# Moving the state update of a four-layer scan kernel off VectorE: TensorE adds the old state, ScalarE copies, GpSimd adds one tile of three itself

**Trace summary.** The page is one execution under the profiler, slowest core; times in us unless marked ns, Lnnn a source line. Parts: engine busy times, 40 slices in busy tenths (PEclk is TensorE's granted clock), DMA queues, the critical chain, the costliest instruction groups (busy, mean ns, idle before and its releaser), DMA issues. The chain is left out here.

```text
span 4634.9 us, 41476 instructions
## 1 busy us (share of the span) xinstructions
PE 3075.0 (66%) x12610; PEld 2216.0 (48%) x12610; DVE 3567.8 (77%) x3372; ACT 1507.0 (33%) x2663; POOL 1742.9 (38%) x1110
## 2 busy tenths in 40 slices
PE   7677773754768758768758759759768227655554
PEld 5555552533546546646536546536546115323232
DVE  6999998268888888888888888887887852656564
ACT  5444452143343343343343443443343310000000
POOL 0000000036565565566566565566565650000000
PEclk9888886876878978879879879879879668555555
DMA  7454543264577567577567568567557526999999
GB/s 292 199 234 183 249 174 138 98 183 104 141 195 191 151 181 208 129 192 217 137 179 218 140 177 224 129 177 205 151 148 206 119 63 241 422 423 423 423 423 399
DMA packets 249936, 982.84 MB, mean 212 GB/s; under 512 B 16320, under 2 KB 85440, under 8 KB 235408
## 3 DMA queue, kind: packets, MB, share of 16 engines
q1 hardware_dynamic: 172960, 654.67, 39.0%
q0 software_dynamic: 42992, 174.98, 18.7%
q10 hardware_dynamic: 33792, 151.00, 7.9%
HBM read 640.54 MB, written 184.32 MB: 178 GB/s over the span
## 5 line engine op out<-in xcount | busy, mean ns | idle before, releaser
L1207 DVE TENSOR_TENSOR_SCAN st<-dA,work_ps 128x1152 f32<-128x1152 f32 x384 | 980.7, 2554 | 224.2 <-DMA xy<-st 73.7
L829 PE MATMUL mm_ps<-us,wring 128*128 128x288 f32 x3072 | 773.7, 414 | 405.4 <-DVE zs L1232 203.7
L998 ACT ACTIVATE dA<-xy,neg_a 128x256 f32<-128x256 f32 x1536 | 651.5, 497 | 934.5 <-DVE st L1207 875.0
L829 PEld LDWEIGHTS mm_ps<-us,wring 128*128 128x128 f32 x3072 | 593.2, 194 | 582.2 <-DVE us L1217 160.2
L771 POOL TENSOR_TENSOR st<-st,bc 128x1152 f32<-128x1152 f32 x288 | 803.6, 2790 | 176.9 <-DVE st L1207 176.1
L829 PE MATMUL mm_ps<-hid,wring 128*128 128x288 f32 x2304 | 622.6, 433 | 131.6 <-DVE zs L1232 79.2
L371 PE MATMUL sums<-xb,st_con 128*128 128x288 f32 x2048 | 534.8, 426 | 204.8 <-DMA xb<-x_dram 204.8
L829 PEld LDWEIGHTS mm_ps<-hid,wring 128*128 128x128 f32 x2304 | 465.5, 204 | 288.3 <-issue 91.6
L371 PEld LDWEIGHTS sums<-xb,st_con 128*128 128x128 f32 x2048 | 409.8, 201 | 329.4 <-issue 211.1
L1402 DVE TENSOR_TENSOR xa<-xa,acc 128x1152 f32<-128x1152 f32 x256 | 336.6, 1351 | 270.3 <-DMA xa<-x_dram 256.5
L1191 DVE TENSOR_TENSOR work_ps<-bc,work_ps 128x1152 f32<-128x1152 f32 x384 | 521.5, 1358 | 8.7 <-DVE work_ps L1186 1.3
(11 more groups left out here) (159 smaller groups left out, 3798.7 us busy)
## 6 DMA issues: line engine op xcount, KB each, us to landing
xb<-x_dram SPq DMA_DIRECT2D x64, 2304.0 KB, 14.0
xa<-x_dram SPq DMA_DIRECT2D x64, 2304.0 KB, 49.1
out_dram<-xa ACTq DMA_DIRECT2D x64, 2304.0 KB, 33.3
wring<-outw_dram SPq DMA_DIRECT2D x128, 768.0 KB, 5.1
xy<-st POOLq DMA_DIRECT2D x144, 576.0 KB, 5.6
wring<-inp_dram SPq DMA_DIRECT2D x96, 768.0 KB, 4.7
odd<-st POOLq DMA_DIRECT2D x120, 576.0 KB, 5.2
wring<-pe_dram SPq DMA_DIRECT2D x48, 1024.0 KB, 5.3
```

The costliest lines, as they stand in the source:

```text
L829: ins = pe.matmul(mm_ps[:, k, 0:TOK], lhs(n), rhs(n), start=(n == 0), stop=(n == ksteps - 1))
L998: ins = act.activation(v, d, func, bias=bias, scale=neg_a[:, h, a:a + 1])
L1207: dve.tensor_tensor_scan(st[:, n % NST, :], dA[:, n % NDA, :], drive_ps, 0.0, ALU.mult, ALU.add).then_inc(scanned, 1)
```

**Old kernel.**

| what | value |
|---|---|
| time, median of 3 (lowest to highest) | 4630.42 us (4627.99 to 4636.67) |
| the profiled execution's own time, its span | 4636.56 us, 4634.9 us |
| mean granted TensorE clock, of full speed | 0.787 |
| VectorE (DVE) busy | 3567.8 us, 77% of the span |
| TensorE (PE) busy, its weight loads (PEld) | 3075.0 us, 66%; 2216.0 us, 48% |
| GpSimd (POOL) busy | 1742.9 us, 38% |
| ScalarE (ACT) busy | 1507.0 us, 33% |

**Computes.**

```python
v = _gn(x)                                   # 32 groups of channels
xp = v.reshape(B, C, 3, H // 3, 3, W // 3).mean(axis=(3, 5))
tok = xp.reshape(B, C, 9).transpose(0, 2, 1) @ pe_w + pe_b
h = (tok - mu) / jnp.sqrt(var + LN_EPS) * ln_g + ln_b
xs, z = split(h @ in_w)                      # 2 x 1536
xc = silu(conv3(xs) + conv_b)
d_r, Bp, Cp = split(xc @ xproj_w)            # 48, 16, 16
delta = softplus(d_r @ dtproj_w + dtproj_b)
dA = exp(delta[..., None] * -exp(A_log))     # layer 3: 1 + delta * A
dBu = delta[..., None] * Bp[:, :, None, :] * xc[..., None]
s = dA_i * s + dBu_i                         # over the 9 tokens
y = einsum('bdn,bn->bd', s, C_i)             # 16 states
y = (y + xc * D_param) * silu(z)
out = (y @ out_w).transpose(0, 2, 1).reshape(B, C, 3, 3)
x = x + resize(out, (B, C, H, W), 'bilinear')
```

**Change tried.**

- An output product gets one more matmul: the identity times the state chunk, into the same bank. ScalarE copies the bank to the chunk two steps later; VectorE's add goes.
- GpSimd issues one transfer for each chunk that adds the new state to both loaded images; VectorE's two adds go. `ldp` goes too, and the image is loaded straight into `xy`.
- Of the three tiles added to a total, GpSimd adds the second tile of the block with an instruction of its own, and the third and fourth stay transfers, the fourth issued a step later. The gate of a block moves from step 0 to step 2 of the next.
- The scan's tile ring grows from 3 to 4, the weight ring from 2 to 3 buffers (12 tiles of 128 columns each, so `pe` weights are cut anew).
- The energy weight, an elementwise multiply of `us`, is folded into constants; ScalarE's squares in the statistics become nine instructions with a scale each, and one multiply of 288 elements is added at the norm.
- The tables of steps move: output products lie at steps 4 to 17 instead of 2 to 19.

The core of the diff:

```diff
-NDA, NST = 2, 3
+NDA, NST = 2, 4
 STEPS = KI * NQ
 MB = 4
+WR = 3
+WT = 12
...
-MODES_STEP = 3
+MODES_STEP = 4
 SKIP_STEP = 1
-BACK_STEP = [2, 3, 4, 6, 7, 8, 9, 10, 12, 13, 14, 15, 16, 17, 18, 19]
-CHUNK_STEP = [BACK_STEP[c * JC + JC - 1] + 1 for c in range(CHUNKS)]
+BACK_STEP = [4, 5, 6, 7, 7, 8, 9, 10, 12, 13, 13, 14, 14, 15, 16, 17]
+COPY_LAG = 2
+
+STATE_STEP = [BACK_STEP[c * JC + JC - 1] + COPY_LAG for c in range(CHUNKS)]
+CHUNK_STEP = [n + 2 for n in STATE_STEP]
...
+            def store_s(t, h, c):
+
+                for j in range(c * JC, (c + 1) * JC):
+                    k, uses = t.bank("out", j)
+                    after(mm_free[k], FREE + uses + 1)
+                sp.dma_start(s_d[h, c], lds[:, c % 2, :]).then_inc(s_stored[c % 2], 16)
...
+                if c < 2 and t.here is not None:
+                    after(h_ready, s * KH)
+                if c < 2 and t.back is not None:
+                    after(scanned, t.s * STEPS)
+                if c >= 2:
+                    after(ge_done, s * CHUNKS + c - 1)
+                if c >= 2 and t.back is not None:
+                    after(yhat_ready, FREE + t.s)
+                for a, buf in ((1, xy[:, h, c * CHUNK:(c + 1) * CHUNK]), (0, ldr[c % 2])):
...
-                if q > 1:
-                    pool.wait_ge(added, adds(s, n - 1) * 16)
+                if q == 1:
+                    pool.tensor_tensor(to, to, st[:, n % NST, :], ALU.add).then_inc(added_first, 1)
+                    return
+                if q == 2:
+                    pool.wait_ge(added_first, s * (KI - 1) + n // NQ + 1)
+                else:
+                    pool.wait_ge(added[q - 1], adds(s, n) * 16)
                 pool.sem_inc(pool_steps, 1)
-                pool.dma_start(to, st[:, n % NST, :], accum_op=ALU.add).then_inc(added, 16)
+                pool.dma_start(to, st[:, n % NST, :], accum_op=ALU.add).then_inc(added[q], 16)
...
+            def add_state(t, h, c):
+
+                for j in range(c * JC, (c + 1) * JC):
+                    k, n = t.bank("out", j)
+                    pool.wait_ge(mm_free[k], FREE + n + 1)
+                pool.wait_ge(pr_full[c % 2], ((t.s + 1) * (CHUNKS // 2) + c // 2 + 1) * 32)
+                pool.sem_inc(pool_steps, 1)
+                pool.dma_start(p_and_r(h, c), twice(lds[:, c % 2, :]), accum_op=ALU.add).then_inc(pr_added[c % 2], 16)
+
             def run(t):
+                for n in range(STEPS):
+                    if t.here is not None:
+                        weigh(t.s, t.h, n)
+                        m, q = n // NQ, n % NQ
+                        if q in (1, 2):
+                            add(t.s, t.h, n)
+                        if q == 0 and m > 0:
+                            add(t.s, t.h, n - 1)
+                        if q == 2 and m > 0:
+                            gate(t, m - 1)
+                    if t.back is not None and t.front is not None:
+                        for c in on(n, STATE_STEP):
+                            add_state(t, 1 - t.h, c)
...
-            def product(t, e, ksteps, lhs, rhs):
+            pe.wait_ge(cgrp_read, 1)
+
+            def product(t, e, ksteps, lhs, rhs, plus=None):
 
                 k, uses = t.bank(*e)
                 pe.wait_ge(mm_free[k], FREE + uses)
                 for n in range(ksteps):
-                    ins = pe.matmul(mm_ps[:, k, 0:TOK], lhs(n), rhs(n), start=(n == 0), stop=(n == ksteps - 1))
+                    ins = pe.matmul(mm_ps[:, k, 0:TOK], lhs(n), rhs(n), start=(n == 0), stop=(not plus and n == ksteps - 1))
+                if plus:
+                    ins = pe.matmul(mm_ps[:, k, 0:TOK], ident, plus(), start=False, stop=True)
                 ins.then_inc(mm_done, 1)
...
+                    def state_before():
+                        c = i // JC
+                        if i % JC == 0:
+                            pe.wait_ge(s_full[c % 2], ((s - 1) * (CHUNKS // 2) + c // 2 + 1) * 16)
+                        return chunk4(lds[:, c % 2, :])[:, :, i % JC, :]
+                    product(t, e, KI, lambda n: w[:, n * P:(n + 1) * P], lambda n: us[:, hf, n * TOK:(n + 1) * TOK], state_before)
...
+            def copy_out(t, n):
+
+                for j in on(n - COPY_LAG, BACK_STEP):
+                    c, k = j // JC, t.bank("out", j)[0]
+                    act.wait_ge(mm_done, t.made("out", j))
+                    act.activation(chunk4(lds[:, c % 2, :])[:, :, j % JC, :],
+                                   mm_ps[:, k, 0:TOK].rearrange("p (g n) -> p g n", g=HG), ACT.Copy).then_inc(mm_free[k], 1)
...
-                for j in on(n - 1, BACK_STEP):
-                    c, k = j // JC, t.bank("out", j)[0]
-                    if j % JC == 0:
-                        dve.wait_ge(s_full[c % 2], ((s + 2) * (CHUNKS // 2) + c // 2 + 1) * 16)
-                    dve.wait_ge(mm_done, t.made("out", j))
-                    v = chunk4(lds[:, c % 2, :])[:, :, j % JC, :]
-                    dve.tensor_tensor(v, v, mm_ps[:, k, 0:TOK].rearrange("p (g n) -> p g n", g=HG), ALU.add
-                                      ).then_inc(mm_free[k], 1)
...
-                for c in on(n, CHUNK_STEP):
-                    k = c % 2
-                    dve.wait_ge(pr_full[k], (s * (CHUNKS // 2) + c // 2 + 1) * 32)
-                    dve.wait_ge(s_full[k], (s * (CHUNKS // 2) + c // 2 + 1) * 16)
-                    if t.back is not None:
-                        read_out(t, "out", c * JC + JC - 1)
-                    dve.tensor_tensor(xy[:, h, c * CHUNK:(c + 1) * CHUNK], ldp[k], lds[:, k, :], ALU.add).then_inc(p_sum, 1)
-                    dve.tensor_tensor(ldr[k], ldr[k], lds[:, k, :], ALU.add).then_inc(r_sum, 1)
...
-                to_modes(dve, o, along_y(tmp, MT * HB), along_y(uv, MT * HB))
-                if g == GROUPS - 1:
-                    dve.tensor_tensor(images(uv), images(uv), en, ALU.mult).then_inc(yhat_ready, 1)
-                else:
-                    o.done(dve.tensor_tensor(images(uv), images(uv), en, ALU.mult))
+                to_modes(dve, o, along_y(tmp, MT * HB), along_y(uv, MT * HB), yhat_ready if g == GROUPS - 1 else None)
```

More of the change, by code:

```diff
@@ L73, in interpolation, with energy_scales @@
     return r
+def energy_scales():
+    con, _ = constants()
+    return [float(np.sqrt(con[0, C_EN + k])) for k in range(T)]
 def constants():
@@ L94, in constants @@
     con[:, C_ONE:C_ONE + P] = 1.0 / HID
[L95 to L99, removed]
+    en = 0.5 * e / n
+    con[:, C_RS:C_RS + T] = 1 / (e * en)
+    con[:, C_PS:C_PS + T] = e / (lam * n * (PIX // T)) / en
+    con[:, C_LE:C_LE + T] = lam / e * en
+    con[:, C_EN:C_EN + T] = en ** 2
+    con[:, C_IE:C_IE + T] = en / e
     rmat = np.kron(ry, rx).T
@@ L124 @@
 XP_STEP = TANH_STEP[-1]
-DT_STEP = [[XP_STEP + 1, 5, 20][m // MT] for m in range(KI)]
-Z_STEP = [n for n in (0, 1, 11, GN_STEP - 1, LN_STEP, LN_STEP + 2) for _ in range(2)]
+DT_STEP = [[XP_STEP + 1, 8, 21][m // MT] for m in range(KI)]
+SIZES_LAG = 2
+Z_STEP = [n for n in (0, 5, 13, GN_STEP + 1, LN_STEP, IN_STEP[-1] + 1) for _ in range(2)]
 assert DT_STEP[0] < STEPS - 2
-assert all((m - NZ) * NQ + 5 <= n <= m * NQ + 2 for m, n in enumerate(Z_STEP))
+assert all((m - NZ) * NQ + 7 <= n <= m * NQ + 2 for m, n in enumerate(Z_STEP))
 def on(n, steps):
@@ L157, in __init__ @@
                 todo += [("in", i) for i in on(n, IN_STEP)]
-                todo += [("xp", i) for i in range(2) if n == XP_STEP]
+                todo += [("xp", i) for i in range(KI // XW) if n == XP_STEP]
                 todo += [("dt", m) for m in on(n, DT_STEP) if m < MT]
@@ L162, in __init__ @@
         self.product = {e: i for i, e in enumerate(e for e in every if e[0] != "xp")}
[L163 to L167, removed]
+        self.chunks, self.at = [], []
+        for n, todo in enumerate(self.steps):
+            for kind, i in todo:
+                if kind == "pe":
+                    begun = [w for w in range(PEW) if w * WT // CJ == i]
+                    self.chunks += [("pe", w, ("pe", (w * WT + WT - 1) // CJ)) for w in begun]
+                    self.at += [n] * len(begun)
+                elif kind in ("out", "xp"):
+                    self.chunks.append((kind, i, (kind, i)))
+                    self.at.append(n)
+                elif kind in ("in", "z") and i % 2 == 0:
+                    self.chunks.append((kind, i, (kind, i + 1)))
+                    self.at.append(n)
+        assert not front or [e[0] for e in self.chunks[-WR:]] == ["xp"] * WR
+        self.chunk = {(kind, i): n for n, (kind, i, _) in enumerate(self.chunks)}
 FIRST, SLOT_0, MIDDLE, SLOT_LAST, ENDING = (Plan(*which) for which in (
@@ L173 @@
 ROUND = 2 * len(MIDDLE.product), 2 * len(MIDDLE.chunks)
-assert ROUND[0] % MB == 0
+assert ROUND[0] % MB == 0 and ROUND[1] % WR == 0
 class Order:
@@ L269, in to_modes @@
     o.link(dve.scalar_tensor_tensor(dst(2), src(1), -2.0, dst(0), ALU.mult, ALU.add))
-    o.link(dve.tensor_tensor(dst(0), dst(0), src(1), ALU.add))
```

(91 more changed lines are left out.)

108 lines of the change are left out of this document (55 added, 53 removed).

**After the run.** New time over old: 0.9686, so faster.

The changed kernel takes 4486.09 us (median of 4 runs, 4484.98 to 4490.61), the kernel before 4632.62 us in the same runs: a ratio of 0.9686, 95% interval 0.9669 to 0.9703, so 146.5 us or 3.1% less. The profiled execution took 4486.52 us, with a span of 4484.8 us and a mean granted TensorE clock of 0.801.

The account below looks back on a forecast made before the run. VectorE was taken to set the pace mostly, TensorE in the output products. Gains of 192 us (state adds, energy multiply, tile waits) plus 55, less 20 for contention, made 227 us: 4405 us predicted, 4290 to 4520 in 8 cases of 10.

Parts of the forecast that it names:

- VectorE sets the pace most of the time: In the layers: VectorE is the limit, except in the output products, where TensorE is busy 27 to 28 of every 30 us.
- 87 us of state adds: VectorE in the layers: half of its 174 us of state adds counted as lost to the change, leaving 87 us gained.
- 25 of the energy multiply: VectorE in the layers: the energy multiply goes, 24.7 us in these rows, counted as 25 us gained.
- 80 of tile waits: VectorE's scans: of 123.3 us idle until an adding transfer frees a tile, some 80 us go.
- 55 of the product wait: VectorE ahead of the product adds: its 165.5 us wait for TensorE becomes looser, through ScalarE; a third, 55 us, may go.
- The output stretch is TensorE's and the scans feel it through ScalarE: Output products: 128 identity matmuls are added; ScalarE waits for products ahead of decay factors, so scans still feel TensorE's pace.
- 20 us for more contention with GpSimd: VectorE's adds between SBUF tiles, 2203 ns beside a busy GpSimd: 20 us charged for more of that.
- GpSimd would hold its weighing back behind its own adds: GpSimd's stream: weighing waits behind 252 us of adds and state transfers, scans lack tiles, near 4720 us; slower given 0.08.

**Why the prediction was right or wrong.**

The main cause of the gain is a shorter loop that gives a scanned tile back, called quick tiles below: GpSimd adds a block's second tile itself instead of by transfer, the transfer of the fourth goes out a step later, when it no longer has to wait for the third's, and there is a fourth tile in the ring. With these put back (three transfers one after another, three tiles) and all the rest of the change kept, the kernel took 4668.02 us: 182 us more than the changed kernel (4486.09 us), and 38 us more than the kernel before. Neither half does it alone: the ring put back alone costs 91 us (4577.56 us), the old way to sum a block put back alone 165 us (4650.91 us). In the last of these the scans wait only 101.6 us for tiles (30.1 in the change), but GpSimd waits 714.6 us for landings and holds back what stands behind them in its stream. Which part of the new sums pays, GpSimd's own add, the later transfer or the later gate, was not tried one by one.

The second cause is that VectorE no longer adds the output products to the state. With these product adds and the adds of the state to the loaded images back on VectorE and the tiles left quick, the kernel took 4573.65 us, 88 us more than the change; with the image adds alone back on VectorE 4482.27 us, no more than the change. The tables of steps were not set anew for either run. These amounts do not add up to 146.5 us, as each counts only while the other is in place: the rest of the change without quick tiles costs 38 us, quick tiles with all state adds on VectorE bring 57 us (0.9876, with the change's smaller parts, such as the weight ring of 3), and both together bring 146.5.

Faster was forecast, and the kernel is faster; 4405 us was forecast and 4486 measured, 227 us against 146.5 us gained. That the time lies within the range given, 4290 to 4520 us, is in part luck: one term that was added up is worth nothing and another more than twice what was counted. Point by point:

- *"VectorE sets the pace most of the time", and TensorE in the stretch of the output products.* This is the step that failed. VectorE had the largest busy time, but its waits were signs of another limit, the return of scanned tiles through GpSimd's stream. With the quick tiles alone taken out of the change, VectorE is busy 194 us less than in the kernel before (3373.6 against 3567.8 us), and the kernel takes 38 us more. And when each output product in the kernel before was cut to two thirds, the time did not change (0.9987, 0.9966 to 1.0009): VectorE's wait for products fell from 165.5 to 62.1 us and the scans' wait for tiles rose from 123.3 to 228.4 us. Tiles came back no sooner, so less work in between was more wait.
- *Four terms added up (87 us of state adds, 25 of the energy multiply, 80 of tile waits, 55 of the product wait).* They were priced by the size of each wait or busy time, as if they were independent. The image adds, 120.7 us of VectorE's time of which half was counted, are worth nothing net of the transfers that replace them. The quick tiles, counted as 80 us, are worth 182 us when taken out of the change. The product adds and their wait, counted as about 27 + 55 us, are worth 88 to 91 us, with quick tiles. The energy multiply was not tried by itself.
- *The output stretch is TensorE's and the scans feel it through ScalarE.* Right for the changed kernel, and not for the kernel before, by the cut just told. After the change TensorE fills 115 of 120 us of such a stretch while VectorE uses 76; the scans wait 262.4 us for ScalarE's factors, and ScalarE 416 us for products ahead of its copies in the layers. Cutting the products to two thirds brought a further 106 us in the changed kernel (4380.24 us), some of it behind the last scan. This stretch is where the rest of VectorE's 221.6 us went: the six slots that hold output products and the next layer's front work gained 13 us each, the one without output products 47 us.
- *20 us for more contention with GpSimd.* Not seen in the sum. The adds and multiplies that went had 226.5 us by the page and views of before (67.1 + 64.5 + 57.0 + 37.9), and VectorE's total fell by 221.6 us. Single lines moved both ways: the short product of 288 elements ahead of the drive rose from 73.6 to 89.1 us, the step sizes fell from 52.7 to 42.7 us.
- *GpSimd would hold its weighing back behind its own adds (the way to a slower kernel).* It did not: its new adds take 2663 and 2627 ns and its 453 us of waits for landings at the issues went; in the change it waits for scans (450.4 us ahead of the weighings of the second to fourth tiles).

**What to carry to other kernels.**

An engine's busy time and its waits are not prices: before counting them, ask what returns the buffer that the next instruction needs, and follow that loop (scan, weigh, add by transfer, free) around. A chain of transfers that wait for each other in one engine's stream, and a ring too short for it, hide each other: mended one at a time in the changed kernel without either they brought 17 us (the ring) or 90 us (the chain), together 182 us. Here work was worth moving off an engine where it made that engine wait in order, as the product adds did, and not where the engine idled anyway, as with the image adds.

**What the hardware showed that was not expected.**

- The same VectorE add of 1152 elements with both inputs in SBUF took 1657 ns on average in one place and 3173 ns right behind it in another, in the run with the two image adds back on VectorE. Of the 24 adds of the second place, 6 ran with no GpSimd instruction beside them and took 1350 to 1352 ns; the other 18 overlapped one and took 3775 to 3793 ns. Of the first place's 24, 18 overlapped one too and took 1331 to 2641 ns, so the overlap alone does not settle the length. The short product `work_ps<-xr,us` took between 440 and 2679 ns in the change; scans, with one input in PSUM, took 2552 to 2556 ns in every run. The Trainium skill (SBUF — State Buffer, Who interferes with whom) says that a VectorE instruction with two SBUF inputs contends with a GpSimd instruction that reads SBUF, and that the port pair they share is an exclusive lock. The trace agrees with that: the adds beside GpSimd took some 2430 ns longer, near the 2626 to 2921 ns that GpSimd's multiplies and adds of a tile took on average in the changed kernel, and the scans none.
- A transfer that adds one 576 KB chunk to two places (1152.0 KB in the view of transfers) landed 11.4 us after its issue in the change (median), against 5.3 to 6.3 us for one tile of 576 KB:

```profile
xr<-st POOLq DMA_DIRECT2D x96, 576.0 KB, 6.3
...
odd<-st POOLq DMA_DIRECT2D x80, 576.0 KB, 5.3
...
xr<-lds POOLq DMA_DIRECT2D x24, 1152.0 KB, 11.4
```
